# Weaving VectorE's small chains between its large operations in a graph network kernel

### What does this kernel compute?

```
h = relu(layernorm(x));  x = x + gat(h)          # feat = h @ W1, elu, then @ W2
h = relu(layernorm(x));  x = x + attention(h)    # q, k, v = h @ Wq, h @ Wk, h @ Wv
h = relu(layernorm(x));  x = x + hyperbolic(h)
h = relu(layernorm(x));  x = x + gcn(h)          # two graph convolutions, then @ Wp

def hyperbolic(x):
    h_raw = x @ W.T + b
    h = h_raw / max(norm(h_raw), 1e-12) * sigmoid(x @ mag_w.T + mag_b) * 1.5
    ...
    h_poincare = expmap0(h + agg)                # tanh(|u|) * u / |u|
    return where(norms > 0.95, h_poincare * (0.95 / (norms + 1e-08)), h_poincare)
```

### Which lines change?

In all stages a chain of dependent VectorE operations no longer begins with a drain and a cleared semaphore; its semaphore counts on. The reciprocal root has 7 operations in place of 11: a seed without a shift and one polynomial in place of three Newton steps.

```diff
-    def restart(self):
-
-        self.eng.drain()
-        self.eng.sem_clear(self.sem)
-        self.n = 0
-
...
 
-def rsqrt(nc, link, y, v, a, times=1.0):
+def rsqrt(nc, link, y, v, a, times=1.0, h=None):
 
     V = nc.vector
-    n = link.go(V.tensor_scalar(a.bitcast(I32), v.bitcast(I32), 1, None, ALU.logical_shift_right))
+    h = v if h is None else h
+    scale, c3, c2, c1, c0 = RSQRT[times]
+    n = link.go(V.tensor_scalar(y.bitcast(I32), v.bitcast(I32), -0.5, RSQRT_SEED, ALU.mult, ALU.add))
     yield
     link.need(n)
-    n = link.go(V.tensor_scalar(y.bitcast(I32), a.bitcast(I32), -1.0, RSQRT_SEED, ALU.mult, ALU.add))
+    n = link.go(V.tensor_tensor(a, y, y, ALU.mult))
     yield
-    for f in (1.0, 1.0, times):
+    link.need(n)
+    n = link.go(V.scalar_tensor_tensor(h, a, scale, v, ALU.mult, ALU.mult))
+    yield
+    link.need(n)
+    n = link.go(V.scalar_tensor_tensor(a, h, c3, h, ALU.add, ALU.mult))
+    yield
+    for c in (c2, c1):
         link.need(n)
-        n = link.go(V.tensor_tensor(a, y, y, ALU.mult))
+        n = link.go(V.scalar_tensor_tensor(a, a, c, h, ALU.add, ALU.mult))
         yield
-        link.need(n)
-        n = link.go(V.scalar_tensor_tensor(a, a, -0.5 * f, v, ALU.mult, ALU.mult))
-        yield
-        link.need(n)
-        n = link.go(V.scalar_tensor_tensor(y, a, 1.5 * f, y, ALU.add, ALU.mult))
-        yield
+    link.need(n)
+    n = link.go(V.scalar_tensor_tensor(y, a, c0, y, ALU.add, ALU.mult))
+    yield
     link.need(n)
 
```

```diff
-            xin = ph.sb("xin", [P, 4, G, D])
+            xin = ph.sb("xin", [P, XS, G, D])
...
-            hr = ph.sb("hr", [P, 2, G, F2W])
+            hr = ph.sb("hr", [P, 3, G, F2W])
...
-                            hold(pe, s["g"], b.n + 1, pp)
                             for q in range(2):
+                                hold(pe, s["g"], b.n * 2 + (q + 1), pp)
                                 turn_half(g, q, turns_before(at, "b"))
...
+                    def first_rows(n):
+
+                        if 0 <= n < U:
+                            hold(act, s["stats"], n + 1, pa)
+                            if n:
+                                hold(act, s["tp_h"], turns_before(At(n - 1, 0, 0, 4), "c"), pa)
+                            for r in range(G):
+                                relu = nc.scalar.activation(h1[:, r, :], xin[:, n % XS, r, :], ACT.Relu,
+                                                            bias=nm[:, (n + 1) % 2, r:r + 1],
+                                                            scale=rt[:, (n + 1) % 2, r:r + 1])
+                                if r % 2:
+                                    relu.then_inc(s["h1_h"], 1)
+
+                    def third_product(d, q):
+
+                        hold(act, s["mmc_h"], d.n * 2 + (q + 1), pa)
+                        nc.scalar.activation(hr[:, d.n % 3, 2 * q:2 * q + 2, :], mm[PAIR["c", q]][:, :, 0:F2W],
+                                             ACT.Copy).then_inc(s["hr_h"], 1)
+
                     def unit(at):
...
-                            for r in range(G):
-                                relu = nc.scalar.activation(h1[:, r, :], xin[:, a.slot4, r, :], ACT.Relu,
-                                                            bias=nm[:, last_turn, r:r + 1],
-                                                            scale=rt[:, last_turn, r:r + 1])
-                                if r % 2:
-                                    relu.then_inc(s["h1_h"], 1)
-                        if d.alive(U):
-                            hold(act, s["ho"], d.n - 1, pa)
-                            hold(act, s["x3"], d.n - 1, pa)
-                            for q in range(2):
-                                hold(act, s["mmc_h"], d.n * 2 + (q + 1), pa)
-                                nc.scalar.activation(hr[:, d.slot, 2 * q:2 * q + 2, :], mm[PAIR["c", q]][:, :, 0:F2W],
-                                                     ACT.Copy).then_inc(s["hr_h"], 1)
                         if z.alive(U):
                             hold(act, s["f1_h"], z.n * 2 + 2, pa)
-                            hold(act, s["g"], z.n, pa)
+                            hold(act, s["g"], z.n * 2, pa)
                             nc.scalar.activation(zm[:, :, :], f1o[:, z.slot, :, 0:D], ACT.Relu, scale=-1.0)\
                                 .then_inc(s["zm"], 1)
-                        if a.alive(U):
-                            copy_turned(at, "a", a, 0)
-                        if e.alive(U):
-                            hold(act, s["unc"], e.n + 1, pa)
-                            nc.scalar.activation(th[:, :], unc[:, :], ACT.Tanh).then_inc(s["tanh"], 1)
+                        if d.alive(U):
+                            hold(act, s["x3"], d.n - 2, pa)
+                            hold(act, s["ho"], d.n - 2, pa)
+                            third_product(d, 0)
                         if z.alive(U):
                             hold(act, s["zm"], z.n + 1, pa)
                             nc.scalar.activation(zm[:, :, :], zm[:, :, :], ACT.Exp, scale=-1.0).then_inc(s["exp"], 1)
+                        if d.alive(U):
+                            third_product(d, 1)
+                        if a.alive(U):
+                            copy_turned(at, "a", a, 0)
                         if c.alive(U):
-                            hold(act, s["stats"], at.n + 1, pa)
+                            hold(act, s["stats"], at.n + 2, pa)
...
-                                                            bias=nm[:, last_turn, G + r:G + r + 1],
-                                                            scale=rt[:, last_turn, G + r:G + r + 1])
+                                                            bias=nm[:, at.slot, G + r:G + r + 1],
...
                             copy_turned(at, "c", c, 2)
                         if e.alive(U):
+                            hold(act, s["unc"], e.n + 1, pa)
+                            nc.scalar.activation(th[:, :], unc[:, :], ACT.Tanh).then_inc(s["tanh"], 1)
                             hold(act, hl_out[e.slot], 16 * e.use, pa)
                             for r in range(G):
-                                last = nc.scalar.activation(ho[:, e.slot, r, 0:258], hr[:, e.slot, r, 0:258], ACT.Copy,
+                                last = nc.scalar.activation(ho[:, e.slot, r, 0:258], hr[:, e.n % 3, r, 0:258], ACT.Copy,
                                                             scale=fac[:, e.slot, r:r + 1])
                             last.then_inc(s["ho"], 1)
+                        first_rows(at.n + 1)
+                    first_rows(0)
                     pipeline(act, U, 5, unit, 4)
 
```

```diff
-                        hold(dve, s["h1_h"], min_int(at.n * 2, 2 * U), pv)
...
-                        yield from rsqrt(nc, link, rt[:, at.slot, :], var[:, :], ra[:, :], ROOT)
-
-                    def shifts(at):
-
-                        if at.back(-1).alive(U) or at.back(2).alive(U):
-                            V.scalar_tensor_tensor(nm[:, at.slot, :], mean[:, :], -0.5, rt[:, at.slot, 0:2 * G],
-                                                   ALU.mult, ALU.mult).then_inc(s["stats"], 1)
-
-                    def norms(at):
-
-                        d = at.back(4)
-                        hold(dve, s["ho"], d.n - 1, pv)
-                        hold(dve, s["tanh"], d.n, pv)
-                        yield from magnitude(nc, link, fac[:, d.slot, :], em[:, d.slot, :], rt[:, at.slot, 2 * G:3 * G],
-                                             un[:, :], unc[:, :], n2[:, d.slot, :])
+                        hold(dve, s["h1_h"], min(n, U) * 2, pv)
+                        hold(dve, s["h2"], min(n - 4, U), pv)
+                        yield from rsqrt(nc, link, rt[:, n % 2, :], var[:, :], ra[:, :], ROOT)
+                        V.scalar_tensor_tensor(nm[:, n % 2, :], mean[:, :], -0.5, rt[:, n % 2, 0:2 * G],
+                                               ALU.mult, ALU.mult).then_inc(s["stats"], 1)
+
+                    def gate(d):
+
+                        hold(dve, s["sq"], d + 1, pv)
+                        hold(dve, s["ho"], d - 1, pv)
+                        k = link.go(V.tensor_scalar(fac[:, d % 2, :], em[:, d % 2, :], 1.0, None, ALU.add))
+                        yield
+                        link.need(k)
+                        k = link.go(V.reciprocal(fac[:, d % 2, :], fac[:, d % 2, :]))
+                        yield
+                        link.need(k)
+
+                    def norms(n, d):
+
+                        r = rt[:, n % 2, 2 * G:3 * G]
+                        V.tensor_tensor(un[:, :], n2[:, d % 2, :], r, ALU.mult)
+                        k = link.go(V.scalar_tensor_tensor(fac[:, d % 2, :], fac[:, d % 2, :], 1.5 / ROOT, r,
+                                                           ALU.mult, ALU.mult))
+                        yield
+                        link.need(k)
```

(173 more changed lines are left out.)

81 lines of the change are left out of this document (13 added, 68 removed).

### What did one profiled run look like?

How to read it: one execution, slowest core, us unless ns; L and a number is a source line. 1 busy time by engine, 2 the same in 40 slices (tenths; PEclk the granted TensorE clock), 3 DMA queues, 4 the chain that set the end, 5 groups by cost and what they waited for, 6 DMA issues and landing times. The chain is left out here.

```text
span 5993.1 us, 77451 instructions
## 1 busy us (share of the span) xinstructions
PE 4608.6 (77%) x21160; PEld 3351.9 (56%) x21160; DVE 4603.5 (77%) x13478; ACT 2965.7 (49%) x7524; POOL 3500.3 (58%) x3009
## 2 busy tenths in 40 slices
PE   3888888888884888865777778888857674887887
PEld 3666666666663666643565545555534443665555
DVE  5888888888886888847999647777768887985554
ACT  2777777777772444432444435555545552331111
POOL 3555445454524767728888278777725433546777
PEclk9999999999996999987888889999978887998998
DMA  3666666667663444425777535555536774554444
GB/s 119 239 242 247 237 243 241 244 242 244 240 236 128 125 123 129 128 71 174 256 243 250 200 110 155 147 151 155 154 103 217 249 241 151 169 159 132 140 156 130
DMA packets 651621, 1096.83 MB, mean 183 GB/s; under 512 B 88390, under 2 KB 471814, under 8 KB 651069
## 3 DMA queue, kind: packets, MB, share of 16 engines
q1 hardware_dynamic: 525754, 837.10, 41.0%
q0 software_dynamic: 125440, 254.79, 14.7%
HBM read 523.88 MB, written 575.95 MB: 184 GB/s over the span
## 5 line engine op out<-in xcount | busy, mean ns | idle before, releaser
L830 PE MATMUL mm<-w,tt 128*128 128x264 f32 x3136 | 736.9, 389 | 0.8 <-ACT tt L874 0.8
L830 PEld LDWEIGHTS mm<-w,tt 128*128 128x128 f32 x3136 | 585.5, 192 | 92.5 <-ACT tt L874 1.0
L1318 POOL DMA_INDIRECT aim<-F,index x392 | 551.7, 1407 | 119.5 <-issue 119.2
L768 POOL DMA_INDIRECT xd<-in_x_dram,index x196 | 218.4, 1114 | 676.0 <-DMA XD<-xd 645.1
L1318 POOL DMA_INDIRECT got<-F,index x392 | 491.9, 1255 | 204.7 <-issue 111.2
L1476 ACT ACTIVATE rows<-acc 128x260 f32<-128x260 f32 (+1 forms) x588 | 227.4, 387 | 623.4 <-PE acc L1467 623.4
L796 POOL DMA_INDIRECT place<-PLACE,place_ix x392 | 425.2, 1085 | 119.5 <-issue 119.5
L820 PE MATMUL tp<-ident,h 128*128 128x128 f32 x1568 | 236.8, 284 | 323.9 <-ACT h L914 162.0
L1463 PE MATMUL acc<-got,sel 128*128 128x260 f32 (+1 forms) x1176 | 425.8, 449 | 74.8 <-DVE sel L1438 68.2
L2487 DVE SCALAR_TENSOR_TENSOR agg<-mask,agg,acc 128x128 f32<-128x128 f32 x784 | 251.8, 343 | 253.5 <-PE acc L2474 144.2
L830 PE MATMUL mm<-wl,tt 128*128 128x264 f32 x1568 | 419.4, 389 | 6.0 <-ACT tt L874 5.8
(11 more groups left out here) (348 smaller groups left out, 13645.7 us busy)
## 6 DMA issues: line engine op xcount, KB each, us to landing
F<-f1o SPq DMA_DIRECT2D x97, 528.0 KB
F<-f2o SPq DMA_DIRECT2D x97, 528.0 KB, 3.4
HL<-ho SPq DMA_DIRECT2D x97, 528.0 KB, 3.7
xin<-in_x_dram SPq DMA_DIRECT2D x97, 512.0 KB
H<-h SPq DMA_DIRECT2D x97, 512.0 KB, 3.7
X<-x3o SPq DMA_DIRECT2D x97, 512.0 KB
out_dram<-oo SPq DMA_DIRECT2D x97, 512.0 KB
drow<-DSTF SPq DMA_DIRECT2D x84, 448.0 KB
```

The source lines that it names most:

```text
L768: nc.gpsimd.indirect_dma_start(out=xd[:, n % 2, t, :], out_offset=None, in_=x, in_offset=bass.IndirectOffsetOnAxis(ap=index[:, tile, 1:2], ...
L830: last = nc.tensor.matmul(mm[PAIR[stage, q]][:, r, 0:F2W], lhs[:, q, 2 * r + k, :], w[:, k, :], start=(k == 0), stop=(k == KB - 1))
L1318: nc.gpsimd.indirect_dma_start(out=buf[:, n % SLOTS, t, :], out_offset=None, in_=table, in_offset=bass.IndirectOffsetOnAxis(ap=index[:, n ...
```

### How fast was the old version?

| | |
|---|---|
| time, median of 3 (lowest to highest) | 5989.83 us (5942.16 to 5991.57) |
| span of the profiled execution | 5993.1 us |
| busy, share of the span: PE, DVE, POOL, ACT | 77%, 77%, 58%, 49% |
| HBM traffic over the span | 184 GB/s |

### Faster or slower?

The kernel now needs 6.8% less time.

The changed kernel took 5581.75 us (5573.9 to 5590.43) beside 5990.7 us for the kernel before, a ratio of 0.932 with a 95% interval of 0.928 to 0.936.

A forecast was written before the change was run, and what follows sets the result against it. TensorE alone was to bound the dense turn: 14.42 us of work plus 0.4 us of waits, 14.8 us, gaining 2.75 us x 98 turns = 270 us, with 10 to 20 us from later stages: 5710 us, range 5650 to 5830.

The forecast's parts named there:

- VectorE as the cause of TensorE's waits, TensorE as the limit: Dense stage: TensorE's 3.15 us idle a turn comes through ScalarE's Relu from VectorE's serial chain; afterwards TensorE alone bounds the turn.
- TensorE's own work: Dense stage: a turn of 17.57 us less 3.15 us of TensorE idle time leaves 14.42 us of work.
- leftover waits: Dense stage: 0.4 us a turn allowed on top of TensorE's work, making the new turn 14.8 us.
- VectorE's new length: Dense stage: VectorE falls from 15.0 to about 13.5 us a turn, large operations 11, small ones 28 x 0.08.
- Later stages: Stages after the dense one: drains and shorter roots, mostly off the path, should give 10 to 20 us more.
- DMA: Dense stage: the DMA share of 0.69 would grow to 0.82, which might cost some tenths of a microsecond a turn.
- the ring as a rival: Dense stage: three engines within 1.5 us, ringed through single buffers; woven order adds 0.8 us a turn, 6068 us; slower 0.03.

### Why was the prediction right in direction and too small?

**The main cause.** The dense stage, the first long one, runs 98 turns of a software pipeline. In it TensorE, the engine with the most to do, waited each turn for VectorE, whose turn was the longer one. Before, a turn of 17.57 us was about 16.3 us of VectorE's operations in their order, with the gaps between dependent small ones and behind its drains, and 1.25 us in which VectorE stood waiting for ScalarE's tanh. The change takes VectorE below TensorE: VectorE is busy 12.7 us a turn, TensorE 900 of 900 us, the turn is 13.78 us, and the dense stage falls from 1780.6 to 1394.1 us, which is 386 of the 410 us between the profiles. The 386 us can be followed from kernel to kernel, in this order. With only the tanh moved ahead by 3 us in the kernel before, the dense stage lost 124.5 us, with no engine's work changed, and from 400 to 1300 us VectorE no longer waited for any other engine. With the 7-operation root beside it, it lost 93.8 us more. The changed kernel with each chain of small operations run through in one place is another 20.0 us shorter; what its later turns, its buffers and the missing drains would give one by one before that was not measured. Weaving the chains between the large operations brings the last 148.2 us.

**VectorE as the cause of TensorE's waits, TensorE as the limit: right.** The prediction said that VectorE's serial chain kept TensorE waiting, and that after the change TensorE would set the turn. With four bias matmuls a turn left out of the changed kernel the dense stage fell by 46.0 us; with VectorE's longer root put back it stayed within 2.0 us, and with one of its two drains a turn put back too. VectorE's wait for the tanh, a third of the dense stage's gain, the prediction did not name; its sum did not need it, since it took the new turn from TensorE's work.

**TensorE's own work: the step that failed.** The prediction took 17.57 us, subtracted the 3.15 us of idle time in the trace's waits, and called the remaining 14.42 us TensorE's own work; it added 0.4 us of leftover waits and came to 14.8 us. Measured: 13.78 us and no waits. The difference of 1.02 us a turn is 100 us over 98 turns, most of the 128 us by which the prediction missed; the rest is 15 us at the ends of the dense stage and 14 in the later stages. Both terms were too large, the first because the waits cost more than their idle time: next to a gap the rows count as busy some time in which, without the gap, the next matmuls run already. Before (columns: start, duration, engine, line, operation, idle time and what ended it):

```profile
1018.12 0.61 PE L830 MATMUL mm<-wl,tt 128*128 128x264 f32 x2
1019.85 0.66 PE L820 MATMUL tp<-ident,h 128*128 128x128 f32 x4 [1.12 <-ACT h L885]
1020.84 0.66 PE L820 MATMUL tp<-ident,h 128*128 128x128 f32 x4 [0.33 <-ACT h L885]
1021.33 3.73 PE L830 MATMUL mm<-w,tt 128*128 128x264 f32 x16
1026.74 1.09 PE L820 MATMUL tp<-ident,h 128*128 128x128 f32 x8 [1.69 <-ACT h L914]
1027.67 3.73 PE L830 MATMUL mm<-w,tt 128*128 128x264 f32 x16
```

and after:

```profile
911.86 0.61 PE L832 MATMUL mm<-wl,tt 128*128 128x264 f32 x2
912.30 1.03 PE L822 MATMUL tp<-ident,h 128*128 128x128 f32 x8
913.17 3.73 PE L832 MATMUL mm<-w,tt 128*128 128x264 f32 x16
916.74 1.04 PE L822 MATMUL tp<-ident,h 128*128 128x128 f32 x8
917.61 3.73 PE L832 MATMUL mm<-w,tt 128*128 128x264 f32 x16
```

The first ten matmuls (x2, x4, x4) count as 0.61 + 0.66 + 0.49 = 1.76 us of busy time with two gaps between them, and the same ten (x2, x8) take 1.31 us from start to next start without: 0.45 us. The 24 that follow (x16, x8) count as 3.73 + 0.93 = 4.66 us around the gap before the third layer's transposes, and take 4.44 us without: 0.22 us. Together that is 0.67 us, which accounts for the 0.64 us by which 14.42 exceeded 13.78. The second term, 0.4 us of leftover waits, measured nothing: TensorE had none.

The Trainium skill, page "Perfetto Trace Analysis", section "Identifying the Most-Contended Engine", says that matmul busy time is a poor measure of how near TensorE is to its limit, because matmuls are pipelined, and that the arithmetic rate and the busy share of the weight loads should be used instead. The trace agrees on the first: for the same matmuls their busy time fell from 14.4 to 13.8 us a turn, while that of the loads hardly changed (585 of 900 us before and 763 after, 11.4 and 11.7 us a turn). The loads' share was 0.85 where TensorE never idles.

**VectorE's new length: right in kind, a little high.** The prediction had about 13.5 us a turn, from 11 us of large operations and 28 woven ones at 0.08 us (these terms add up to 13.2); measured 830.86 of 900 us, 12.7 us a turn. Weaving was needed: with each chain run through in one place the dense stage took 148 us more, and VectorE, at 15.3 us a turn, waited for no other engine. So were the six input buffers: with five it took 130 us more, with VectorE waiting 2.6 us a turn for the load. With the first layer's Relu not made a turn ahead it took 32 us more.

**Later stages: 10 to 20 us forecast, 24 measured.** Five more profiles of kernels with the same later stages would make it 33 to 39 us, so 24 is not sure to better than some 15 us. With the long root put back the first convolution took 12.4 us more; ScalarE's Relu there had waited 136.7 of 274 us for VectorE's chain. With the drains put back the hyperbolic pass took 9.2 us more.

**DMA, and the ring as a rival.** The prediction feared some tenths of a microsecond a turn from a DMA share of 0.82. The share became 0.87 and TensorE waited for nothing. The rival, that three engines close in load form a ring through single buffers and the woven order adds 0.8 us of wait a turn, did not happen. Of such a ring the kernel before had 1.25 us a turn, VectorE's wait for the tanh, and the change removed it. The 15 us at the ends of the dense stage: 1780.6 less 98 turns of 17.57 us leaves 59 us before, 1394.1 less 98 of 13.78 us leaves 44.

### What carries over to other kernels?

When no engine of a software pipeline is full, follow one turn around until the same event comes again: if the pieces add up to the turn, that path is the limit. Count an engine's gaps between dependent operations as its own time: VectorE, busy 85%, set 16.3 of the 17.57 us. On that path the cheap gains were to move the one operation that it waited for (a 0.2 us tanh, 124 us), to shorten its chain, and to put the chain's steps between large operations (148 us). What is cut from a chain counts in full on the path and not at all off it: the same four small operations a turn were worth 82 us before and 2 after. When estimating where an engine that waits often will end up, take its pace from start to start in a stretch without gaps and not from the turn less its idle time.

### What did the runs show of the hardware beyond expectation?

TensorE ran without a gap for 900 us with ScalarE busy 97% and VectorE 92% beside it, at a granted clock of 1.00, the 2.4 GHz level; without the bias ScalarE reached 99%. HBM traffic in that stretch was 310 GB/s, with 320 in the run without the bias, beside 242 GB/s in the same stretch before, and no engine of the product chain waited for a transfer. A dependent small VectorE operation began 0.20 us after the one it needs, while independent ones began 0.08 us apart although each lasts about 0.17 us: they overlap, and that overlap is what weaving uses. A drain at the start of each of VectorE's dense turns left 0.20 us of idle time behind it (13.2 us in 65 turns) and cost the stage nothing there, because TensorE set the turn.
